# Sixteen probability buffers and no zero columns ahead of the second pass, in a four-layer decoder kernel

### What does this kernel compute?

```python
def sdpa(q, k, v, mask):                       # layer 2: 16 heads of 8
    scores = einsum('bhqd,bhkd->bhqk', q, k) / sqrt(HD)
    scores = where(mask, scores, -1e30)
    return einsum('bhqk,bhkd->bhqd', softmax(scores, axis=-1), v)
# L0_attn:   16 heads of 8, causal, alibi
# L1_attn:   16 heads of 8, every key ("full")
# L2_attn_g: 16 heads of 8, causal;  L2_attn_l: the same, a local window of 32 keys
# L1_xattn, L2_xattn, L3_attn: heads of 64 ("wide"); L0_xattn, L3_xattn: heads of 8, keys of the context
```

### What was edited?

Thin attentions have 16 probability buffers in place of 12: four in `p` and twelve, not eight, in the tile of the values, which are laid out anew within the same size. The causal and local attentions no longer put a product of 256 zero columns into the second-pass bank ahead of each second-pass step; the parameter of `keep_warm` that served it is gone.

```diff
-THIN_V, CTX_V, MORE_P = 16 * 32, 8 * 1024, 4096
+THIN_V, CTX_V, MORE_P, THIN_P = 16 * 32, 8704, 2176, 16
...
-    def keep_warm(self, e, count, bank=IDLE_BANK, wide=BANK):
+    def keep_warm(self, e, count, bank=IDLE_BANK):
         for _ in range(count):
-            e.matmul(self.ps[:, bank, 0:wide], self.identity_b[:, :], self.idle[:, 0:wide], start=True, stop=True,
+            e.matmul(self.ps[:, bank, :], self.identity_b[:, :], self.idle[:, :], start=True, stop=True,
                      skip_group_check=True)
...
     def probs(self, n):
         co = self.sub.core
-        if self.wide or n % 12 < 4:
-            return co.p[:, n % (4 if self.wide else 12), :]
-        at = MORE_P + (n % 12 - 4) * N
+        if self.wide or n % THIN_P < 4:
+            return co.p[:, n % (4 if self.wide else THIN_P), :]
+        at = MORE_P + (n % THIN_P - 4) * N
         return co.v[:, at:at + N]
 
     def probs_free(self, e, n):
         if self.wide and n >= 4:
             e.wait_ge(self.sub.s["valued"], n - 3)
-        elif not self.wide and n >= 12:
-            e.wait_ge(self.sub.s["valued"], self.used[self.order[n - 12]])
+        elif not self.wide and n >= THIN_P:
+            e.wait_ge(self.sub.s["valued"], self.used[self.order[n - THIN_P]])
...
                     e.wait_ge(s["guarded"], (u + 1) * self.guards)
-                if self.pattern in ("causal", "local"):
-                    co.keep_warm(e, 1, EXPO_BANK + n % 2, 256)
```

### Where does the old version spend its time?

One profiled execution on the slowest core, in us unless ns is written; L12 is line 12 of the kernel. 1 busy time (PEld: TensorE's weight loads), 2 busy tenths in 40 slices (PEclk: granted clock), 3 DMA queues, 4 the chain that ended last, 5 costly groups with the idle time before them and its releaser, 6 DMA issues. The chain is left out here.

```text
span 1104.7 us, 13654 instructions; the slowest of 8 cores (1080.2 to 1104.7 us)
## 1 busy us (share of the span) xinstructions
PE 945.3 (86%) x4829; PEld 572.7 (52%) x4829; DVE 624.5 (57%) x1390; ACT 505.1 (46%) x1018; POOL 39.9 (4%) x53
## 2 busy tenths in 40 slices
PE   2988888989878888999987878879879988889988
PEld 1554535644324344455653544458445654677657
DVE  2654374667442656776546752675657645685434
ACT  1344362344352476665522444235437524774432
POOL 3000000000000200000011000000200000001000
PEclk9898997977698999999999899989989998899689
DMA  4000100010000000000000000100000020001200
GB/s 126 1 1 1 68 13 29 11 67 1 0 1 12 11 1 0 1 1 1 1 31 30 1 1 1 52 1 2 8 1 1 1 79 32 1 1 41 122 1 6
DMA packets 3488, 20.88 MB, mean 19 GB/s; under 512 B 657, under 2 KB 1118, under 8 KB 2654
## 3 DMA queue, kind: packets, MB, share of 16 engines
q1 hardware_dynamic: 3422, 20.02, 5.3%
HBM read 19.88 MB, written 0.13 MB: 18 GB/s over the span
## 5 line engine op out<-in xcount | busy, mean ns | idle before, releaser
L550 PE MATMUL ps<-idle,identity_b 128*128 128x512 bf16 (+1 forms) x607 | 178.3, 378 | 34.9 <-ACT v L1730 12.6
L1730 ACT ACTIVATE p<-ps 128x512 f32<-128x512 f32 (+6 forms) x244 | 125.6, 526 | 161.0 <-PE ps L1528 94.3
L1623 DVE TENSOR_REDUCE guard_thin<-ps 128x1 f32<-128x512 f32 (+4 forms) x256 | 120.3, 495 | 97.9 <-PE ps L1483 66.0
L1552 PE MATMUL ps<-p,v 128*128 128x512 f32 (+5 forms) x368 | 149.5, 505 | 0.0
L1531 PE MATMUL ps<-q_heads,k_parts 128*128 128x512 f32 (+4 forms) x288 | 119.2, 436 | 14.5 <-ACT v L1730 8.1
L550 PEld LDWEIGHTS ps<-idle,identity_b 128*128 128x128 bf16 x607 | 60.6, 104 | 107.8 <-issue 36.9
L1526 PE MATMUL ps<-q_high,k_both 128*128 128x512 f32 (+4 forms) x184 | 109.4, 595 | 2.5 <-DVE q_low L1637 2.4
L1480 PE MATMUL ps<-k_parts,q_heads 128*128 128x512 f32 (+4 forms) x256 | 107.9, 442 | 3.8 <-DVE guard_thin L1623 3.3
L1730 ACT ACTIVATE v<-ps 128x512 f32<-128x512 f32 (+5 forms) x148 | 66.7, 473 | 89.2 <-PE ps L1568 61.2
L1623 DVE TENSOR_REDUCE guard_wide<-ps 128x1 f32<-128x512 f32 (+1 forms) x128 | 81.6, 655 | 18.2 <-PE ps L1480 12.3
L1531 PEld LDWEIGHTS ps<-q_heads,k_parts 128*128 128x128 f32 x288 | 60.8, 212 | 50.0 <-ACT v L1730 25.4
(11 more groups left out here) (337 smaller groups left out, 1586.6 us busy)
## 6 DMA issues: line engine op xcount, KB each, us to landing
gate_up<-in_L_ffn_gate_up SPq DMA_DIRECT2D x1, 2816.0 KB, 15.0
weights_odd<-in_L_ffn SPq DMA_DIRECT2D x1, 2135.0 KB, 8.8
weights_odd<-in_L_attn SPq DMA_DIRECT2D x1, 2113.0 KB, 7.9
weights_odd<-in_L_xattn SPq DMA_DIRECT2D x1, 2050.0 KB, 7.8
weights_odd<-in_L_ffn SPq DMA_DIRECT2D x1, 1540.0 KB, 8.6
weights_odd<-in_L_xattn SPq DMA_DIRECT2D x1, 1359.0 KB, 5.7
weights_even<-in_L_xattn SPq DMA_DIRECT2D x1, 832.5 KB, 5.6
weights_odd<-in_L_attn_g SPq DMA_DIRECT2D x1, 816.5 KB, 4.1
```

Of the source, the lines that this page charges most:

```text
L550: e.matmul(self.ps[:, bank, 0:wide], self.identity_b[:, :], self.idle[:, 0:wide], start=True, stop=True, skip_group_check=True)
L1552: last = e.matmul(ps[:, VALUE_BANK + g % 2, first:first + m], co.v[0:keys, self.v_cols(pos, t)], self.probs(n)[0:keys, place], start=opens ...
L1623: last = e.tensor_reduce(g[:, qt:qt + 1], bank[:, i * LOCAL:i * LOCAL + m], AX.X, ALU.max, negate=True)
L1730: e.activation(self.probs(n)[0:keys, 0:m], bank, ACT.Exp, scale=self.scale).then_inc(s["probs"], 1)
```

### What were the times without the change?

| | us |
|---|---|
| median of 3 runs | 1115.4 |
| lowest and highest of them | 1100.94, 1150.11 |
| the profiled execution | 1106.5 |
| its span, slowest core (core 3) | 1104.7 |
| TensorE busy in the span | 945.3 (86%) |
| VectorE busy | 624.5 (57%) |
| ScalarE busy | 505.1 (46%) |

### What was expected?

TensorE was taken to set the pace in the thin attentions. Savings of 8 + 8 + 6 + 8 = 30 us, off a 1115 us median or 1106.5 us profiled, left 1076 to 1085 us; likeliest 1080 us, range 1057 to 1103 us.

### Faster or slower?

Run time went down by 4.5%.

| | before | after |
|---|---|---|
| median of 4 runs each, us | 1110.47 | 1057.91 |
| lowest and highest | 1100.94, 1150.11 | 1055.11, 1117.59 |
| ratio of times | | 0.955, 95% interval 0.944 to 0.965 |
| profiled execution: time, and span of its slowest core | 1106.5, 1104.7 | 1057.7, 1055.9 |

The kernel became 4.5% faster. Some executions have the cores of one die at a lower granted clock than the rest; the ratios leave them out. The same kernel measured once more on another occasion gave 0.953 (0.937 to 0.969).

What follows compares the result with a forecast made beforehand.

Steps and rivals of the forecast that it cites:

- The mechanism of the wait: Thin attentions: with 12 buffers TensorE waits for an exponential held by a later value product; 16 end this, 9.7 us in the first causal layer.
- The causal stages: First and second causal layers: sixteen buffers take back 8 us of TensorE's waits in each.
- 6 us in layer 1's full attention: Layer 1's full attention: sixteen buffers save 6 us, since it has the same 64 steps as a causal layer.
- may add or take some: Granted clock, left unpriced: 0.50 in a stretch behind waits of the first causal layer; shorter waits should make that rarer.
- The zero columns: Second-pass steps of causal and local attentions: dropping the zeros saves 0.05 us a step, 8 us over 160 steps.
- The strongest way to the other side: Two causal layers: without zeros TensorE's clock falls, some 20 us more each, about 1130 us; chance of slower 0.07.

### Why the forecast had the direction right and the size too small

**The main cause.** Sixteen probability buffers ended a wait of TensorE for ScalarE, and with it the falls of the clock that the waits brought on. The changed kernel took 1057.9 us, 0.955 of the time before. With the zero columns put back and sixteen buffers kept, the first causal stage took 95.0 to 95.8 us instead of 106.1 to 106.5 at the same mean clock, 0.98, and the full attention's stage 113.4 us instead of 139.2 us. With twelve buffers and no zeros the kernel was slower than before, 1.015 times its time.

**The mechanism of the wait** was that a value product comes up to 14 steps after its first probability, so that with twelve buffers the exponential that frees TensorE's next bank waits behind it. It is confirmed by its edge. Fourteen buffers gave sixteen's stage lengths in the first causal and the full attention to 0.1 us, and in the first causal attention no exponential waited for a value product. Thirteen lost 2 us in the first causal stage and 3 us in the full one at the same clock; in the second causal one they lost 5 to 6 us beside fourteen, a part of it by a clock that fell to half near its end. Twelve, without zeros, brought back 9.0 us of waits for ScalarE in the first causal attention, where sixteen left 0.6 us.

**The causal stages.** 8 us each were expected from the waits. The first gave 11 us at equal clock, more than the 9.7 us of waits listed for it. The second went from 117.3 to 103.3 us by both parts together. With the zeros put back its clock was never full, but it can be split at the other level: where the clock stood at 0.81, the stage took 116.0 us with sixteen buffers and 256 zero columns and 113.3 us with sixteen and none. So the zeros are some 3 us of the 14, and by estimate the buffers some 11 us.

**The full attention, the step that failed.** "6 us in layer 1's full attention" should have been 25 us, from 139.2 to 113.9 us, and this one term is nearly all of the gap between the 30 us of the forecast and the 49 us between the profiled executions (the two causal stages gave 5 us more than forecast, the stages without a term lost 4 us together). It was argued from the number of steps alone, with no row of its own, and the attention was taken to end at 325 us where it ends at about 345 us. The trace of the kernel before has 12.4 us of TensorE's waits for ScalarE there, and 1.2 us are left after. At the same mean clock, 0.91, the stage took 128.2 us before and 113.4 us after: 15 us went with the waits, of which the list names about 12. Five of the eight cores of the kernel before, the slowest among them, took 139.2 us at 0.79: 11 us are the clock.

**The clock** was left out of the sum with "may add or take some". It followed the waits: in the two kernels with twelve buffers that stage had a mean granted clock of 0.79 on 10 of 16 cores, 0.87 on 3 and 0.91 on 3; in the six profiles with thirteen buffers or more it was 0.90 to 0.95 on all 48. It fell from the full level (2.4 GHz) to half of it (1.2 GHz). Falls within the first 45 us of the stage are in all eight kernels; later ones, among the short waits between the value products, stand on all 16 cores with twelve buffers and on none of the 48 with more. The Trainium skill, "TensorE: Matmul & The Clock Gate", Part 1 (the HAM clock gate), says that the clock is halved by default and that activity of the engine releases it. By that rule a TensorE with fewer pauses should be at half clock less often, and the trace agrees: 0.79 became 0.91 in this stage on the slowest core.

**The zero columns.** 0.05 us a step, 8 us in all, was expected. The timeline shows the 0.05 us between neighbours (0.09 to 0.04 us), but over the first causal stage the 64 steps gave 2 us, 0.03 us a step, and the waits for VectorE's maxima grew from 2.9 to 3.1 us; where the rest of the difference went is open. For the local stage 1.4 us came, 1.6 us by the forecast's price.

**The strongest way to the other side** was that without zeros TensorE falls to the lower level in the causal layers. That happens, but only with twelve buffers: 112 to 118 us in the first causal stage and up to 134 us in the second. The two parts of the change do not add. In the first causal stage (106.9 us before, median core) the buffers alone gave 95.5 us, leaving out the zeros alone 115.2 us, both together 93.9 us; the whole kernel came to 0.972, 1.015, and 0.953 to 0.955 of the time before, the 0.972 with some 10 us of the lower clock, 0.81, in the second causal stage. The zeros paid for themselves while the waits were there, and cost 2 us in a stage once they were gone.

**The total.** 1080 us had been forecast with 30 us less; it was 1057.9 us, near the low end of the range of 1057 to 1103 us.

**Open.** Why the second causal stage stood at a clock of 0.81 on some cores and not on others in the same execution was not tried, nor whether fewer buffers or zeros make it more frequent; the profiles with thirteen buffers and with 256 zeros put back had it there on all eight cores. The traces show only that it costs 10 us there without zeros and 13 us with 512 columns of them (110.1 to 122.9 us), and that the changed kernel in two executions had it on none and on four of its cores.

### What carries over to other kernels?

Count, in the order in which the steps are issued, how many steps lie between writing a buffer and the last read of it, and give at least that many buffers. Here the count was 14: one short cost 2 to 3 us in a 64-step attention, two short 11 us and more, and the wait stood at the engine that feeds the writer, not at the line that reads the buffer. When a forecast takes waits away, look up each stage that has them by its own rows and price the clock too: here waits of at most 1.1 us each went with 11 us lost by the clock, beside 15 us lost at an equal clock. Filler products had a worth here only beside such waits, so try them again, with and without, after each change that removes idle time.

### What did the runs show of the hardware?

A 256-column product of zeros ahead of a product cost 0.03 us a step over a stage where TensorE had few waits, and twice the columns 0.11 us ((100.2 - 93.4) / 64). With the waits of twelve buffers in that stage the same 256 columns kept the clock at full through the attention on six of eight cores, and without them it fell to half on all eight.
